# Attention and diffusion over a 4096-node graph: order of the quarters in the prologue

## The edit

The second power is taken ahead of any load; two loads each stand between the later powers, and two come last. The quarters are turned in the order 0, 2, 1, 3 and projected in the same order. Quarter 2 uses bank 4 and quarter 1 uses bank 0; they were the other way round. Fourteen filler matmuls stand between the first turn and the first projection. `C_PBS` is computed directly from the maximum and released ahead of the other two shifts. The high half of the first 512 columns of `c` is packed by VectorE, that of the second by ScalarE, and ScalarE instead of VectorE copies both to `cbp`, one after the other.

```diff
@@ -290,7 +290,8 @@
 
-        H_BANK = (4, 4, 0, 4)
+        H_BANK = (4, 0, 4, 4)
+        TURNS = (0, 2, 1, 3)
 
         G_PARTS = [(0, 2), (2, R)] + [(q * R, (q + 1) * R) for q in range(1, C)]
@@ -348,11 +349,14 @@
 
             chunk_cols = [slice(q * R, (q + 1) * R) for q in range(C)]
             power(POW_LN0[0], rstd, 0, chunk_cols[0])
+            power(POW_LN0[1], rstd, 0, chunk_cols[1])
             pool.wait_ge(x_loaded[C - 1], 16)
-            for m in range(LOADS):
+            for q in range(2, C):
+                load(2 * q - 4)
+                load(2 * q - 3)
+                power(POW_LN0[q], rstd, 0, chunk_cols[q])
+            for m in range(2 * C - 4, LOADS):
                 load(m)
-            for q in range(1, C):
-                power(POW_LN0[q], rstd, 0, chunk_cols[q])
 
             def make_G(part, t0, t1):
                 product, high = H32[:, t0:t1, 0:D], gbuf[:, t0:t1, 0:D]
@@ -430,21 +434,21 @@
                 ins.then_inc(h0_ready[q], 1)
 
             def keep_h0T(q):
-                act.wait_ge(h0T_psum, q + 1)
-                nc.scalar.activation(h0T[:, q * CW:(q + 1) * CW], area(q % 2), ACT.Copy).then_inc(h0T_ready, 1)
+                k = TURNS.index(q)
+                act.wait_ge(h0T_psum, k + 1)
+                nc.scalar.activation(h0T[:, q * CW:(q + 1) * CW], area(k % 2), ACT.Copy).then_inc(h0T_ready, 1)
 
             norm0(0)
             keep_h0T(0)
             norm0(1)
-            for q in range(1, C):
+            for q in TURNS[1:]:
                 keep_h0T(q)
-            act.wait_ge(shift_ready, 1)
 
             def c_exp(q):
                 act.wait_ge(s_psum, q + 1)
                 if q == C - 1:
-                    act.wait_ge(c_ready, 1)
+                    act.wait_ge(c_ready, 2)
                 nc.scalar.activation(c_full(q), area(2), ACT.Relu, bias=col(C_PBS),
                                      scale=1 - SLOPE).then_inc(c_step, 1)
                 act.wait_ge(c_step, 3 * q - 2)
@@ -454,25 +458,29 @@
                                      scale=P_SCALE * BELOW).then_inc(c_step, 1)
 
             def place_c(q):
-                act.wait_ge(c_ready, q + 1)
+                act.wait_ge(c_ready, q + 2)
                 wait(act, p_ready, q * T)
                 nc.scalar.activation(cbp, cb[:, q * CW:(q + 1) * CW], ACT.Copy).then_inc(c_placed, 1)
 
             halves_of = [slice(f * HW, (f + 1) * HW) for f in range(2)]
             act.wait_ge(s_psum, 1)
+            act.wait_ge(shift_ready, 1)
             for w in halves_of:
                 nc.scalar.activation(c_full(0)[:, w], area(0)[:, w], ACT.Relu, bias=col(C_PBS),
                                      scale=1 - SLOPE).then_inc(first_c, 1)
+            act.wait_ge(shift_ready, 2)
             nc.scalar.activation(vj[:, :], H32[:, :, D], ACT.Exp, bias=col(C_M8R),
                                  scale=1 - SLOPE).then_inc(vg_ready, 1)
             nc.scalar.activation(gj[:, :], H32[:, :, D], ACT.Exp, bias=col(C_M2R), scale=SLOPE).then_inc(vg_ready, 1)
             for f, w in enumerate(halves_of):
                 act.wait_ge(first_c, f + 1)
                 nc.scalar.activation(c_full(0)[:, w], c_full(0)[:, w], ACT.Exp, scale=-1.0).then_inc(first_c, 1)
+            act.wait_ge(first_c, 4)
+            nc.scalar.activation(halves(cb[:, halves_of[1]])[:, 1, :], c_full(0)[:, halves_of[1]], ACT.Copy,
+                                 scale=P_SCALE * BELOW).then_inc(first_c, 1)
             for f, w in enumerate(halves_of):
-                act.wait_ge(first_c, f + 3)
-                nc.scalar.activation(halves(cb[:, w])[:, 1, :], c_full(0)[:, w], ACT.Copy,
-                                     scale=P_SCALE * BELOW).then_inc(first_c, 1)
+                act.wait_ge(c_ready, f + 1)
+                nc.scalar.activation(cbp[:, w], cb[:, w], ACT.Copy).then_inc(c_placed, 1)
             nc.scalar.activation(col(C_E0), col(C_NB), ACT.Exp).then_inc(scal_ready, 1)
             for q in range(1, C):
                 c_exp(q)
@@ -534,7 +542,7 @@
                 row_sums(c)
                 norm1(c)
                 if c == 0:
-                    act.wait_ge(c_ready, C)
+                    act.wait_ge(c_ready, C + 1)
             squares(C - 2)
             dis_h(C - 2)
 
@@ -634,20 +642,22 @@
 
             def turn_h0(q):
                 pe.wait_ge(h0_ready[q], 1)
-                if q >= 2:
-                    pe.wait_ge(h0T_ready, q - 1)
+                k = TURNS.index(q)
+                wait(pe, h0T_ready, k - 1)
                 for t in range(R):
-                    mm = pe.transpose(area(q % 2)[:, t * P:(t + 1) * P], h0[:, q * R + t, :], ident[:, :])
+                    mm = pe.transpose(area(k % 2)[:, t * P:(t + 1) * P], h0[:, q * R + t, :], ident[:, :])
                 mm.then_inc(h0T_psum, 1)
 
             def project(q):
-                pe.wait_ge(h0T_ready, q + 1)
+                k = TURNS.index(q)
                 if q == 0:
+                    pe.wait_ge(h0T_ready, 1)
                     pe.wait_ge(wprod_kept, 4)
-                if q == 2:
+                if H_BANK[q] == 0:
                     pe.wait_ge(h0T_ready, C)
-                elif q >= 1:
-                    pe.wait_ge(H_kept, (q + 1) // 2)
+                elif k >= 1:
+                    pe.wait_ge(h0T_ready, k + 1)
+                    pe.wait_ge(H_kept, (k + 1) // 2)
                 for t in range(R):
                     mm = pe.matmul(acc(H_BANK[q], t, A), h0T[:, (q * R + t) * P:(q * R + t + 1) * P], wtr,
                                    start=True, stop=True)
@@ -663,12 +673,13 @@
 
             keep_clock(110, 3)
             turn_h0(0)
+            keep_clock(14, 3)
             project(0)
+            turn_h0(2)
             turn_h0(1)
-            turn_h0(2)
-            project(1)
             turn_h0(3)
             project(2)
+            project(1)
             project(3)
             pe.wait_ge(H_kept, 3)
             scores(0, (0,))
@@ -893,7 +904,7 @@
                     op0=ALU.max, op1=ALU.mult).then_inc(h0_ready[q], 1)
 
             def keep_H(q):
-                dve.wait_ge(H_psum, q + 1)
+                dve.wait_ge(H_psum, TURNS.index(q) + 1)
                 for k, n in BANKS:
                     t0 = q * R + k * BK
                     ins = nc.vector.tensor_tensor(H32[:, t0:t0 + n, :], accs(H_BANK[q], k, n),
@@ -935,7 +946,7 @@
             nc.vector.tensor_scalar(col(C_BSC), beta, 1.0 / HN_SCALE ** 2, None, ALU.mult)
             nc.vector.scalar_tensor_tensor(out=col(C_NB), in0=beta, scalar=-1.0, in1=beta, op0=ALU.mult, op1=ALU.min)
             pro.link(nc.vector.tensor_scalar(col(C_AS), col(C_BAS), 1 - SLOPE, None, ALU.mult))
-            for q in range(1, C - 1):
+            for q in TURNS[1:C - 1]:
                 keep_H(q)
 
             dve.wait_ge(H_psum, C)
@@ -957,9 +968,10 @@
                                     ALU.max).then_inc(rmax_one, 1)
             keep_last(*BANKS[1])
             dve.wait_ge(rmax_all, 1)
-            nc.vector.tensor_scalar(col(C_M2R), ps[:, 7, 400:401], -SLOPE, None, ALU.mult)
-            pro.link(nc.vector.tensor_scalar(col(C_M8R), ps[:, 7, 400:401], -(1 - SLOPE), None, ALU.mult))
-            nc.vector.tensor_tensor(col(C_PBS), col(C_AS), col(C_M8R), ALU.subtract).then_inc(shift_ready, 1)
+            nc.vector.scalar_tensor_tensor(out=col(C_PBS), in0=ps[:, 7, 400:401], scalar=1 - SLOPE, in1=col(C_AS),
+                                           op0=ALU.mult, op1=ALU.add).then_inc(shift_ready, 1)
+            nc.vector.tensor_scalar(col(C_M8R), ps[:, 7, 400:401], -(1 - SLOPE), None, ALU.mult)
+            nc.vector.tensor_scalar(col(C_M2R), ps[:, 7, 400:401], -SLOPE, None, ALU.mult).then_inc(shift_ready, 1)
             keep_last(*BANKS[2]).then_inc(H_kept, 1)
 
@@ -984,11 +996,16 @@
             def first_low_c():
                 for f in range(2):
                     w = slice(f * HW, (f + 1) * HW)
-                    dve.wait_ge(first_c, f + 5)
                     words = halves(cb[:, w])
+                    if f == 0:
+                        dve.wait_ge(first_c, 3)
+                        pro.link(nc.vector.tensor_scalar(words[:, 1, :], c_full(0)[:, w], P_SCALE * BELOW, None,
+                                                         ALU.mult))
+                    else:
+                        dve.wait_ge(first_c, 5)
                     ins = nc.vector.scalar_tensor_tensor(out=words[:, 0, :], in0=c_full(0)[:, w], scalar=P_SCALE,
                                                          in1=words[:, 1, :], op0=ALU.mult, op1=ALU.subtract)
-                ins.then_inc(c_ready, 1)
+                    ins.then_inc(c_ready, 1)
 
             def low_c(q):
                 dve.wait_ge(c_step, 3 * q)
@@ -1060,8 +1077,7 @@
             pack_v()
             weigh_ones()
             first_low_c()
-            dve.wait_ge(c_ready, 1)
-            pro.link(nc.vector.tensor_copy(cbp, cb[:, 0:CW]))
+            dve.wait_ge(c_placed, 2)
```

(2 more changed lines are left out.)

## The computation

```python
# x: 4096 x 128, adj: 4096 x 4096 of zeros and ones
h = max(layernorm(x), 0)
H = h @ W.T + b                                   # b differs from zero
e = leaky_relu(adj * (H @ a_s) + adj * (H @ a_r).T, 0.2)
x = x + softmax(where(adj > 0, e, -9e15), axis=1) @ H
h = max(layernorm(x), 0)
dis = clip(adj.sum(axis=1), 1) ** -0.5
diffusion = (dis[:, None] * adj * dis[None, :]) @ h - h
sim = h @ h.T / (norm(h)[:, None] * norm(h)[None, :])
attn = softmax(beta * sim * adj, axis=1)
out = x + diffusion + sigmoid(alpha) * (attn @ h - h)
```

## Where the time went without the edit

| what | us |
|---|---|
| median of 3 runs (702.77 to 703.66) | 703.53 |
| the profiled execution, and its span | 702.68, 700.9 |
| TensorE busy, VectorE busy, ScalarE busy, GpSimd busy | 677.7, 581.6, 387.4, 176.7 |
| x loaded (all four quarters) by | 11.6 |
| normalization of quarter 3 ends | 27.15 |
| last projection ends | 38.05 |
| first edge weights begin (VectorE) | 47.00 |
| first attention matmul | 48.50 |
| TensorE busy from 94 to 138, and from 138 to 182 | 43.22, 44.00 |

### Its profile

One profiled execution on the slowest core, in us unless ns is written; L12 is line 12 of the kernel. 1 busy time (PEld: TensorE's weight loads), 2 busy tenths in 40 slices (PEclk: granted clock), 3 DMA queues, 4 the chain that ended last, 5 costly groups with the idle time before them and its releaser, 6 DMA issues.

```text
span 700.9 us, 20314 instructions
## 1 busy us (share of the span) xinstructions
PE 677.7 (97%) x8415; PEld 567.3 (81%) x8415; DVE 581.6 (83%) x757; ACT 387.4 (55%) x597; POOL 176.7 (25%) x167
## 2 busy tenths in 40 slices
PE   6699999999999999999999999999999999999995
PEld 5589899999999988888877777777777777777774
DVE  4778899999999946313489999999899999999997
ACT  3322404143542343010088888888888888888883
POOL 4649959678694320000000000000000000000000
PEclk9899999999999999999999999999999999999999
DMA  7941999999992011010000000001000000000001
GB/s 159 105 42 8 103 107 94 94 91 99 96 92 26 1 24 40 16 31 16 2 1 1 0 0 1 1 1 30 0 1 1 1 30 0 1 1 1 30 0 30
DMA packets 34785, 24.11 MB, mean 34 GB/s; under 512 B 9904, under 2 KB 34608, under 8 KB 34736
## 3 DMA queue, kind: packets, MB, share of 16 engines
q0 software_dynamic: 17408, 16.78, 27.0%
q1 hardware_dynamic: 17328, 6.62, 3.8%
HBM read 69.54 MB, written 2.10 MB: 102 GB/s over the span
## 4 chain that ended last, share of the span: by engine, by line
PE 74%; DVE 14%; issue 5%; DMA 2%; ACT 2%; POOL 2%; SPq 1%; DVEq 0%; ACTq 0%
PE ps L781 18%; PE ps L755 12%; PE ps L698 7%; PE ps L695 7%; PE ps L700 7%; PE ps L796 6%; PE ps L794 6%; PE ps L797 6%; DVE stage L1191 5%; DVE wt L1186 4%; DVE wt L1004 1%; PE ps L633 1%; PE ps L652 1%; PE ps L659 1%; DMA res<-x 1%
## 5 line engine op out<-in xcount | busy, mean ns | idle before, releaser
L781 PE MATMUL ps<-gbuf 128*128 128x512 f16 x768 | 186.6, 379 | 0.0
L794 PE MATMUL ps<-cbuf,stage 128*128 (+1 forms) x1024 | 182.3, 220 | 1.2 <-DVE stage L1191 1.2
L1186 DVE SCALAR_TENSOR_TENSOR wt<-ps,sc,adj 128x1024 f32<-128x1024 f32 x128 | 164.3, 1283 | 22.7 <-DVE stage L1191 13.8
L796 PE MATMUL ps<-cbuf,stage 128*128 (+1 forms) x1024 | 182.5, 222 | 0.0
L797 PE MATMUL ps<-cbuf,stage 128*128 (+1 forms) x1024 | 182.1, 219 | 0.0
L577 ACT ACTIVATE ps<-ps,sc 128x1024 f32<-128x1024 f32 x128 | 150.7, 1178 | 51.1 <-PE ps L781 50.8
L1191 DVE SCALAR_TENSOR_TENSOR stage<-wt,stage 128x1024 f16<-128x1024 f32 x128 | 155.7, 1216 | 1.6 <-ACT stage L583 1.6
L583 ACT ACTIVATE stage<-wt 128x1024 f16<-128x1024 f32 x128 | 135.3, 1057 | 27.8 <-PE ps L797 27.8
L695 PE MATMUL ps<-gbuf,wt 128*128 (+1 forms) x688 | 121.0, 219 | 0.8 <-DVE wt L1004 0.8
L698 PE MATMUL ps<-gbuf,wt 128*128 (+1 forms) x688 | 121.1, 223 | 0.0
L700 PE MATMUL ps<-gbuf,wt 128*128 (+1 forms) x688 | 120.9, 218 | 0.0
(11 more groups left out here) (141 smaller groups left out, 773.6 us busy)
## 6 DMA issues: line engine op xcount, KB each, us to landing
adj<-adjT POOLq DMA_DIRECT2D x64, 256.0 KB, 8.7
res<-x SPq DMA_DIRECT2D x4, 512.0 KB, 6.5
out<-res SPq DMA_DIRECT2D x3, 512.0 KB, 3.2
out<-res SPq DMA_DIRECT2D x2, 256.0 KB, 2.3
adj<-params SPq DMA_DIRECT2D x1, 258.0 KB, 2.7
gbuf<-degs SPq DMA_TRANSPOSE x16, 2.5
adj<-WT SPq DMA_DIRECT2D x1, 64.0 KB, 2.4
```

The source lines that it names most:

```text
L781: mm = pe.matmul(ps[:, 2 * par + f, :], hnT[:, a, bass.ds(t * P, P)], hnT[:, b, bass.ds(c * CW + f * 512, 512)], start=(a, b) == (0, 0), s ...
L794: pe.matmul(acc(4, r, A), hi, hp[:, t, 0:A], start=first and r % BK == 0, stop=False, skip_group_check=True)
L796: pe.matmul(acc(4, r, D), hi, hp[:, t, A:A + D], start=False, stop=False, skip_group_check=True)
L1186: nc.vector.scalar_tensor_tensor(out=wt[:, par, :], in0=area(par), scalar=col(C_E0), in1=adj8[:, n, :], op0=ALU.subtract, op1=ALU.mult).th ...
```

## Timing with the edit

Run time went down by 1.3%.

| | before | changed |
|---|---|---|
| median time of 4 runs (lowest to highest), us | 703.40 (702.77 to 703.66) | 693.82 (693.77 to 693.86) |
| ratio to before, 95% interval | | 0.9865 (0.9848 to 0.9882) |
| span of the profiled execution | 700.9 | 691.8 |
| normalization of quarter 3 ends | 27.15 | 22.10 |
| last projection ends | 38.05 | 29.18 |

The kernel is 9.6 us faster. In the profiles the last projection ends 8.87 us earlier, the fillers that follow end 8.87 earlier, the diffusion begins 9.09 earlier and the span is 9.1 shorter: what was won in the first 30 us arrives whole at the end.

What follows compares the result with a forecast made beforehand. TensorE is almost always busy once attention starts, so only the chain to the first attention matmul at 48.5 us counts. Projections ending 8.65 us earlier, with 0.4 for stretched VectorE operations: 703.5 - 8.65 + 0.4 = 695.3 us, range 693.4 to 698.6.

Steps and rivals of the forecast that it cites:

- The mechanism: Start, before attention: earlier power of quarter 1, no long TensorE gap, clock held; projections end at 29.4 instead of 38.05 us.
- The normalization of quarter 3: VectorE, before turning and projecting: ends at about 22.0 us instead of 27.15.
- VectorE's statistics of quarter 3: VectorE, ahead of quarter 3's normalization: done about 3.9 us earlier, since GpSimd takes quarter 1's power first.
- no long gap after the first projection: TensorE, turns at 19.4, 20.5 and 22.0 us: clock held, where the turns ran at a granted clock of 0.55.
- The row vector's part: Early bias and split packing: first weights some 0.8 us earlier, which buys nothing behind fillers taking 8.48 us after the maximum.
- The 0.4 us taken off the gain: VectorE: operations stretched by GpSimd's edge counts, 0.4 us added to the forecast time.
- 29.4: TensorE, end of the last projection in us: forecast instead of 38.05, 8.65 us less.
- The way to end slower: Attention stage, DMA engines saturated: VectorE waits for late moved loads, losing more than the gain; about 706 us; slower 0.02.

## Review

### Why the prediction was right

The time was forecast at 695.3 us, 8.2 less than before, and measured at 693.82, 9.6 less. The mechanism held; one step of it rested in part on a reason that was not named, and two small terms of the sum were missized.

**Main cause: the powers ahead of the loads.** In the kernel before, GpSimd issued six loads (4.47 us) before it took the powers that three of the four normalizations wait for. With that order alone changed, the kernel took 696.0 us against 703.1, which is 7.1 us less, where the whole change brings 9.6. The normalization of quarter 3 ends 5.05 us earlier in the whole change (27.15 to 22.10). The forecast said 22.0, and gave as the reason that VectorE's statistics of quarter 3 come about 3.9 us earlier. They do, by 3.86, but that alone does not give 22.0. The last instruction of the normalization begins 3.40 us earlier, as it now waits 0.49 for quarter 3's power, and it took 1.23 us instead of 2.88, since GpSimd's first edge count (24.77 to 26.05 before) no longer ran beside it: 3.40 + 1.65 = 5.05. I had not named that second part, so 22.0 was better than its reason.

**The rest of the 8.87 us, to the end of the last projection.** From the end of that normalization to the end of the last projection it was 10.90 us before, 9.33 with the order on GpSimd alone, and 7.08 in the whole change. The first step, 1.57 us, is the clock: the second projection took 3.60 us at the half clock (1.2 GHz) and takes 2.02 at the full one (2.4 GHz). The second, 2.25 us, is the order on TensorE: the turn of quarter 3 and ScalarE's copy of it lay between the second and third projection, and now all turns come first. 5.05 + 1.57 + 2.25 = 8.87. With the order on TensorE, its banks and 14 fillers alone changed, the kernel took 699.9 us, 3.2 less. The two parts apart make 10.3, more than the 9.6 together: each of them, done alone, rescues the slow second projection, and it can be rescued only once. The profiles agree: the last projection ends 6.72 and 3.36 us earlier with the parts alone, which makes 10.08 against 8.87 together. The 1.57 us of the second projection are in both sums; that only 1.21 is counted twice comes from a turn at the half clock (0.27 us) and from small shifts of the normalization in the two.

**The clock held.** Forecast: no long gap after the first projection, so no fall of the clock. In the profile it is 1.00 from 17 to 28 us, where it was 0.55 between 21.5 and 25.3. The 14 fillers between the first turn and the first projection are not the reason: without them the kernel took 693.5 us, with the clock as high. What TensorE had done before that fall was nothing for 2.2 us, and before the one that made the second projection slow (0.52 from 28.5 to 32) nothing for 3.38 us. The first gap is now filled by turns, and between the last turn and the projections 0.27 us are left; the clock held in all four profiles that have both the order on GpSimd and that on TensorE. That filling the gaps is what held it is argued, as two other profiles show a fall behind a gap of 1.1 us.
By the Trainium skill's "TensorE: Matmul & The Clock Gate" (What's actually happening), the array's clock is gated to half when the engine has been idle and its monitor doesn't start with the kernel, so the same code can run differently from one execution to the next. The runs agree: in four kernels whose TensorE program is the same up to there, the same 1.11 us gap was followed by a first projection of 2.05 us in two executions and of 3.81 and 3.65 in the other two. The traces show one thing in which these two differ: the 110 fillers at the start of the kernel took 8.51 and 8.74 us in them, and 7.30 to 7.79 in the six other profiles. The fillers' pace doubles at 10.3 and 10.7 us in the two, and at 7.8 to 8.8 in the six. So the two executions that reached the full pace late lost it early, and the late rise lay ahead of anything that the change moves.

**The row vector's part buys nothing, as forecast.** Alone it gave a ratio of 0.9996 (0.9986 to 1.0005). The first weights are 0.8 us earlier, and the 150 fillers end after them. That the fillers hide it was shown by shortening them to 130: the time fell to 691.9 us with the part, and was 693.95 without it. I had been right on where it is hidden, but would have put its worth at 0.8 us, not 2.0. The first attention matmul comes only 0.68 us earlier by it; the rest is a wait of TensorE for VectorE at 82 us that goes away (see the last section).

**The terms that were missized.** The 0.4 us taken off the gain for VectorE operations stretched by GpSimd's edge counts did not come: a one-column operation did take 1.17 us beside a count, at 23.8, but VectorE was then waiting for TensorE anyway, and after 29.2 the only count was already over. The last projection ended at 29.18, not 29.4: 0.22 us more. A further 0.2 us came in the attention stage, where TensorE's longest wait for VectorE fell from 1.23 to 1.05. And the sum was set off from the median of before, while its durations came from a profiled execution of 702.68 us, one of the shorter ones. From that one, 8.87 less is 693.81, and the changed kernel's was 693.86. The times before spread over 0.9 us, those of the changed kernel over 0.1. That would fit a clock that in the kernel before falls now here, now there. The mean granted clock of each run bears this out in part: of 13 runs of the kernel before, the five at 0.992 or 0.993 took 702.4 to 702.8 us and the eight at 0.990 or 0.991 took 703.0 to 703.8, but of seven later runs two do not fit (703.6 at 0.994, 704.0 at 0.992). Where the clock fell in each is seen only in the profiled executions.

**The way to end slower did not occur.** I had priced loads that come too late at about 706 us. The eleventh load was issued at 29.3, 0.84 earlier than before, well ahead of 34.6, where GpSimd begins to build G, the operand of the attention matmuls, and VectorE waited for a load once in the attention stage, for 0.5 us, as before.

### What to carry to other kernels

A queue that both issues transfers and computes small results for others should give the small results first: six loads at 0.7 us each stood ahead of three short powers that everything waited for, and the first weights, which need the loads, began only at 47.0 us. Fillers that are put in to keep the clock also fix when the next stage may begin; whoever shortens the chain beside them should count them anew, or the gain stays hidden. And effects of parts that share one slow stretch don't add up: time the whole and the parts.

### What the hardware showed

A VectorE instruction with two operands in SBUF and a GpSimd instruction that reads SBUF did not overlap: the packing of 1024 columns took 1.48 us where 0.28 us of a count was left, and 2.54 to 2.87 where a whole count was. The loser waits until the other is through. Which one that is can't be told from the recorded starts: the packing that took 2.54 us starts at 68.13, just ahead of the count at 68.19, and the normalization that took 2.88 starts at 24.27, half a microsecond ahead of the count at 24.77. By the Trainium skill's "SBUF — State Buffer" (Who interferes with whom), such a pair takes turns on a shared port, each for a whole instruction, and the trace agrees, with 70.67 against 69.47 us as the two ends. What I had not expected is the size of its effect on the end: with 20 fillers fewer, attention moved by 0.85 us against GpSimd's counts and the time by 1.9, since both packings fell into better places and a wait of TensorE of 1.05 us went away. A small shift of one engine against another can so be worth more, or less, than itself.

The granted clock fell at different places in executions of like code: at the first projection in two of the profiles, at the turns behind it in two others. A slow first projection (3.65 us instead of 2.05) did not make the end later, since TensorE was waiting for another engine behind it. What cost time was slow work that the others waited for: the second projection (3.60 us instead of 2.02), and, where only the order on TensorE was changed, the turn of quarter 3 (1.87 instead of 1.09).
